# A shared expert split into column halves of 384 and 320, with one mixed gate/up tile

## The edit

The halves become 384 and 320 columns. The wide half has three full tiles. The narrow half has two full tiles and 64 columns over: its last 64 up columns and its last 64 gate columns stand side by side in the weight buffer and are one stationary tile of 128, so one set of 12 matmuls writes up to partitions 0 to 63 and gate to partitions 64 to 127 of one bank half. SiLU reads partitions 64 to 127 and writes 0 to 63. In the down projection the last 64 high rows and their 64 low rows are stacked in one tile of 128 rows, and the last 64 rows of the weights' high part are in it twice, so that two matmuls do what three did. Gate and up weights share one buffer; the staging buffers grow to 384 columns; three small buffers move and two are merged with others. The experts keep their 352 columns. The narrow half is the second of a chunk in the first eight jobs and the first of a chunk in the last eight.

```diff
+        HALF = [NF * P, 2 * F - NF * P]
+        MIX = HALF[1] - (NF - 1) * P
...
-            wh.append([sb(f"wh_g{i}", [P, KC, F], F32R), sb(f"wh_u{i}", [P, KC, F], F32R), sb(f"wh_d{i}", [P, NF, C], F32R)])
-            wl.append([sb(f"wl_g{i}", [P, KC, F], F32R), sb(f"wl_u{i}", [P, KC, F], F32R), sb(f"wl_d{i}", [P, NF, C], F32R)])
+            room = max(HALF[i], F)
+            for parts, name in ((wh, "wh"), (wl, "wl")):
+                ug = sb(f"{name}_ug{i}", [P, KC, 2 * room], F32R)
+                parts.append([ug[:, :, room:2 * room], ug[:, :, 0:room], sb(f"{name}_d{i}", [P, NF, C], F32R), ug, ug[:, :, HALF[1]:2 * HALF[1]]])
...
+            def weights(parts, e, width, i):
+                return parts[e][4 if i == 0 and width == HALF[1] else i]
...
-                        sp.dma_start(stg[i][:], w.rearrange("(k p) f -> p k f", p=P)).then_inc(s_stg[i], 16)
+                        columns = w.rearrange("(k p) f -> p k f", p=P)
+                        if i == 0 and w.shape[1] == HALF[1]:
+                            sp.dma_start(stg[i][:, :, 0:MIX], columns[:, :, HALF[1] - MIX:HALF[1]]).then_inc(s_stg[i], 16)
+                            sp.dma_start(stg[i][:, :, MIX:HALF[1]], columns[:, :, 0:HALF[1] - MIX]).then_inc(s_stg[i], 16)
+                        else:
+                            sp.dma_start(stg[i][:, :, 0:w.shape[1]], columns).then_inc(s_stg[i], 16)
...
-                    sp.dma_start(stg[2][0:F - full * P, full, :], wd[full * P:F, :]).then_inc(s_stg[2], 16)
+                    for at in range(0, 2 * rest if rest == MIX else rest, rest):
+                        sp.dma_start(stg[2][at:at + rest, full, :], wd[full * P:full * P + rest, :]).then_inc(s_stg[2], 16)
...
+                    gate_at = MIX if j.mixed and f == NF - 1 else 0
                     act.wait_ge(gu_ps, NF * j.n + f + 1)
-                    nc.scalar.activation(sil[0:w, f, :], psum[0:w, f, 0:J], ACT.Silu).then_inc(sil_ready, 1)
+                    nc.scalar.activation(sil[0:w, f, :], psum[gate_at:gate_at + w, f, 0:J], ACT.Silu).then_inc(sil_ready, 1)
...
-                    tt(hr[0:w, f, :], sil[0:w, f, :], psum[0:w, f, J:2 * J], ALU.mult).then_inc(hr_ready, 1)
+                    up_at, low = (0, hh[j.e][w:2 * w, f, :]) if j.mixed and f == NF - 1 else (J, hl[j.e][0:w, f, :])
+                    tt(hr[0:w, f, :], sil[0:w, f, :], psum[0:w, f, up_at:up_at + J], ALU.mult).then_inc(hr_ready, 1)
...
+                    if j.mixed and f == NF - 1:
+                        for k in range(KC):
+                            for ww, xx in ((wh, xh), (wh, xl), (wl, xh)):
+                                ins = mm(psum[:, f, 0:J], ww[j.wp][3][:, k, f0:f0 + P], xx[j.xe][:, k, :],
+                                         start=(k == 0 and ww is wh and xx is xh), stop=(k == KC - 1 and ww is wl))
+                        ins.then_inc(gu_ps, 1)
+                        return
...
-                        for aa, ww in ((hh, wh), (hl, wh), (hh, wl)):
-                            ins = mm(psum[:, DN + t, :], aa[j.e][0:w, f, t * P:(t + 1) * P], ww[j.wp][2][0:w, f, :],
+                        three = ((hh, wh, w), (hl, wh, w), (hh, wl, w))
+                        if j.mixed and f == NF - 1:
+                            three = ((hh, wh, 2 * w), (hh, wl, w))
+                        for aa, ww, rows in three:
+                            ins = mm(psum[:, DN + t, :], aa[j.e][0:rows, f, t * P:(t + 1) * P], ww[j.wp][2][0:rows, f, :],
```

More of the change, by code:

```diff
@@ L913, in build @@
         NF = len(FT)
-        top = nc.sbuf_usable_end // 32 * 32 - 4 * (2 * KC * F + NF * C + C + P)
+        HALF = [NF * P, 2 * F - NF * P]
+        MIX = HALF[1] - (NF - 1) * P
+        assert 2 * MIX == P and NF == 3
+        top = nc.sbuf_usable_end // 32 * 32 - 4 * (2 * KC * HALF[0] + NF * C + C + P)
         assert end_b <= top
         where[0] = top
-        stg = [sb("stg_g", [P, KC, F]), sb("stg_u", [P, KC, F]), sb("stg_d", [P, NF, C])]
+        stg = [sb("stg_g", [P, KC, HALF[0]]), sb("stg_u", [P, KC, HALF[0]]), sb("stg_d", [P, NF, C])]
         rin = sb("rin", [E, C])
@@ L963, in _ @@
                         clear(2 * hp + e)
-                sp.dma_start(stg[0][:], A["sg"][:, 0:F].rearrange("(k p) f -> p k f", p=P)).then_inc(s_stg[0], 16)
-                sp.dma_start(stg[1][:], A["su"][:, 0:F].rearrange("(k p) f -> p k f", p=P)).then_inc(s_stg[1], 16)
-                full = F // P
+                sp.dma_start(stg[0][:], A["sg"][:, 0:HALF[0]].rearrange("(k p) f -> p k f", p=P)).then_inc(s_stg[0], 16)
+                sp.dma_start(stg[1][:], A["su"][:, 0:HALF[0]].rearrange("(k p) f -> p k f", p=P)).then_inc(s_stg[1], 16)
+                full = NF - 1
                 sp.dma_start(stg[2][:, 0:full, :], A["sd"][0:full * P, :].rearrange("(k p) c -> p k c", p=P)).then_inc(s_stg[2], 16)
-                sp.dma_start(stg[2][0:F - full * P, full, :], A["sd"][full * P:F, :]).then_inc(s_stg[2], 16)
+                sp.dma_start(stg[2][:, full, :], A["sd"][full * P:HALF[0], :]).then_inc(s_stg[2], 16)
                 sp.dma_start(rin[:], A["router"]).then_inc(s_r, 16)
@@ L1174, in build @@
         both = sb("both", [P, NT, E])
-        slots = sb("slots", [P, NT, E])
-        before_t = sb("before_t", [P, NT, E])
+        slots, before_t = ex, lg
+        le = sb("le", [P, RJOBS, E])
+        slot_f = sb("slot_f", [P, 2, NT])
+        gate = sb("gate", [P, 2, NT])
         upto = sb("upto", [P, E, E])
@@ L1216, in build @@
         base_more = sb("base_more", [P, E])
-        le = sb("le", [P, RJOBS, E])
         exp_of = sb("exp_of", [P, RJOBS])
@@ L1220, in build @@
         exp_i = sb("exp_i", [P, RJOBS], I32)
-        slot_f = sb("slot_f", [P, 2, NT])
         slot_i = sb("slot_i", [P, 2, NT], I32)
-        gate = sb("gate", [P, 2, NT])
         t16 = [sb(f"t16_{i}", [P, NT]) for i in range(6)]
@@ L1316, in __init__, with tile @@
                     self.x, self.xe, self.xn = x, xe, xn
+                    self.width = F if kind == "r" else HALF[wp]
+                    self.mixed = kind == "m" and wp == 1
+                def tile(self, f):
+                    return f * P, min(P, self.width - f * P)
             def router_buffer(c):
@@ L1369, in row_wise, with set_width, loads, split_parts @@
                 return buffer[:].rearrange("p f j -> p (f j)")[:, 0:F]
-            def split_rows(i):
+            def set_width(n):
+                if not isinstance(n, int) or 1 < n < LAST_SET:
+                    return F
+                return HALF[n % 2]
+            def loads(n, i):
+                one = 32 if i == 2 else 16
+                if i == 1:
+                    return one * (n + 1)
+                if not isinstance(n, int):
+                    return one * (n + 1) + 16
+                return one * (n + 1) + 16 * (n > 0) + 16 * (n >= LAST_SET)
+            def weights(parts, e, width, i):
+                return parts[e][4 if i == 0 and width == HALF[1] else i]
+            def split_parts(n, i):
+                w = set_width(n)
                 if i < 2:
-                    return [(slice(0, P), slice(0, KC))]
-                return [(slice(0, P), slice(0, F // P)), (slice(0, F % P), slice(F // P, NF))]
+                    return [(slice(0, P), slice(0, KC), slice(0, w))]
+                if w == F:
+                    return [(slice(0, P), slice(0, F // P), slice(0, C)), (slice(0, F % P), slice(F // P, NF), slice(0, C))]
+                return [(slice(0, P), slice(0, NF), slice(0, C))]
             def acc_row(c, t):
@@ L1394, in gate_up @@
                         sp.wait_ge(wlo_gu, 2 * (n - 1) + i + 1)
-                        sp.dma_start(stg[i][:], w.rearrange("(k p) f -> p k f", p=P)).then_inc(s_stg[i], 16)
+                        columns = w.rearrange("(k p) f -> p k f", p=P)
[4 more added lines that the diff above has]
+                            sp.dma_start(stg[i][:, :, 0:w.shape[1]], columns).then_inc(s_stg[i], 16)
                 def down_weights(n, wd):
                     sp.wait_ge(wlo_d, n)
-                    full = F // P
+                    full = NF - 1
+                    rest = wd.shape[0] - full * P
                     sp.dma_start(stg[2][:, 0:full, :], wd[0:full * P, :].rearrange("(k p) c -> p k c", p=P)).then_inc(s_stg[2], 16)
-                    sp.dma_start(stg[2][0:F - full * P, full, :], wd[full * P:F, :]).then_inc(s_stg[2], 16)
+                    for at in range(0, 2 * rest if rest == MIX else rest, rest):
+                        sp.dma_start(stg[2][at:at + rest, full, :], wd[full * P:full * P + rest, :]).then_inc(s_stg[2], 16)
                 def expert(r):
@@ L1417, in shared_gate_up @@
                 def shared_gate_up(n, u):
-                    gate_up(n, A["sg"][:, u * F:(u + 1) * F], A["su"][:, u * F:(u + 1) * F])
+                    mine = slice(0, HALF[0]) if u == 0 else slice(HALF[0], 2 * F)
+                    gate_up(n, A["sg"][:, mine], A["su"][:, mine])
                 def shared_down(n, u):
```

(35 more changed lines are left out.)

## The computation

```python
x = _layernorm(x + attention(x))                  # stage 1
x = _layernorm(x + causal_convolution(ctx, x))    # stage 2
# stage 3: E = 8, K = 2, D = 512, H = 352, HS = 704
gates = jax.nn.softmax(xf @ router_w.T, axis=-1)
topv, topi = lax.top_k(gates, K)
masked = jnp.zeros_like(gates).at[jnp.arange(n)[:, None], topi].set(topv)
masked = masked / (masked.sum(axis=-1, keepdims=True) + EPS)
def step(acc, p):
    wg_e, wu_e, wd_e, g_e = p
    y = _silu(xf @ wg_e) * (xf @ wu_e) @ wd_e
    return (acc + y * g_e[:, None], None)
routed, _ = lax.scan(step, jnp.zeros_like(xf), (wg, wu, wd, masked.T))
shared = _silu(xf @ sg) * (xf @ su) @ sd          # sg, su: (512, 704); sd: (704, 512)
x = _layernorm(x + routed + shared)
```

## Baseline

| What | Value |
|---|---|
| Median of three runs | 1063.37 us |
| Profiled execution's own time | 1061.71 us |
| Its span | 1059.8 us |
| TensorE matmul busy (PE) | 943.3 us, 89% |
| VectorE busy (DVE) | 759.3 us, 72% |
| ScalarE busy (ACT) | 465.6 us, 44% |
| GpSimd busy (POOL) | 312.4 us, 29% |
| Mean granted TensorE clock | 0.964 |
| Gate and up matmuls (L2068) | six groups of 384, 282 to 289 ns mean |
| Down matmuls (L2101) | three groups of 213 recorded, 390 to 394 ns mean |

### One profiled run, no edit

One profiled execution on the slowest core, in us unless ns is written; L12 is line 12 of the kernel. 1 busy time (PEld: TensorE's weight loads), 2 busy tenths in 40 slices (PEclk: granted clock), 3 DMA queues, 4 the chain that ended last, 5 costly groups with the idle time before them and its releaser, 6 DMA issues.

```text
span 1059.8 us, 18908 instructions
## 1 busy us (share of the span) xinstructions
PE 943.3 (89%) x6636; PEld 818.7 (77%) x6652; DVE 759.3 (72%) x1511; ACT 465.6 (44%) x747; POOL 312.4 (29%) x469
## 2 busy tenths in 40 slices
PE   0679999998984999999578989999999999999994
PEld 0567777777763877777467989999999999999994
DVE  6675887878655699999897552577667667665666
ACT  1525676656651300000255212466566666662332
POOL 2431233311331477777442056000000000005332
PEclk9959999999996999999789999999999999999998
DMA  8323444335501143434400055477888788845333
GB/s 319 75 58 69 103 101 101 90 92 140 140 1 44 50 128 110 129 112 128 140 28 1 2 208 203 150 244 244 290 264 281 257 261 279 248 161 167 120 120 119
DMA packets 80577, 153.17 MB, mean 145 GB/s; under 512 B 7576, under 2 KB 35352, under 8 KB 80512
## 3 DMA queue, kind: packets, MB, share of 16 engines
q1 hardware_dynamic: 73088, 129.23, 39.6%
q0 software_dynamic: 7424, 23.08, 7.3%
HBM read 98.06 MB, written 33.11 MB: 124 GB/s over the span
## 4 chain that ended last, share of the span: by engine, by line
PE 36%; DVE 8%; POOL 3%; issue 2%; ACT 1%; DMA 1%; POOLq 0%; ACTq 0%
PE psum L2068 19%; PE psum L2101 11%; POOL xg L1502 3%; PE psum L2079 3%; PE psum L1995 2%; DVE hl L1829 1%; DVE stats L1687 1%; DVE xs L1681 1%; DVE xl L1818 1%; PE psum L1987 1%; DVE n L1699 0%; DVE hr L1827 0%; ACT hh L1575 0%; DVE got L1871 0%; ACT xh L1544 0%
## 5 line engine op out<-in xcount | busy, mean ns | idle before, releaser
L1138 PE MATMUL psum<-kv,toep 128*128 128x288 f32 x640 | 155.4, 406 | 0.8 <-ACT cT L1036 0.8
L1138 PEld LDWEIGHTS psum<-kv,toep 128*128 128x128 f32 x640 | 121.6, 190 | 34.5 <-ACT cT L1036 1.0
L1511 POOL DMA_INDIRECT got<-yg,slot_i x32 | 32.6, 1018 | 343.4 <-DMA yg<-yout 301.8
L2068 PE MATMUL psum<-xh,wh_g 128*128 128x256 f32 (+1 forms) x384 | 111.1, 289 | 3.5 <-issue 3.5
L1575 ACT ACTIVATE hh<-hr 128x256 fp32r<-128x256 f32 (+1 forms) x96 | 40.2, 418 | 157.8 <-DVE hr L1827 157.8
L2068 PE MATMUL psum<-xl,wh_u 128*128 128x256 f32 (+1 forms) x384 | 108.7, 283 | 0.0
L2068 PE MATMUL psum<-xh,wh_u 128*128 128x256 f32 (+1 forms) x384 | 108.4, 282 | 0.0
L2068 PE MATMUL psum<-xl,wh_g 128*128 128x256 f32 (+1 forms) x384 | 108.3, 282 | 0.0
L2068 PE MATMUL psum<-xh,wl_u 128*128 128x256 f32 (+1 forms) x384 | 108.2, 282 | 0.0
L2068 PE MATMUL psum<-xh,wl_g 128*128 128x256 f32 (+1 forms) x384 | 107.8, 281 | 0.0
L2101 PE MATMUL psum<-wh_d,hh 128*128 128x512 f32 (+1 forms) x213 | 83.9, 394 | 0.0
(11 more groups left out here) (303 smaller groups left out, 2518.5 us busy)
## 6 DMA issues: line engine op xcount, KB each, us to landing
stg_g<-in_wg SPq DMA_DIRECT2D x23, 704.0 KB, 5.5
stg_u<-in_wu SPq DMA_DIRECT2D x23, 704.0 KB, 5.8
stg_d<-in_wd SPq DMA_DIRECT2D x23, 512.0 KB, 4.2
xg<-zero SPq DMA_DIRECT2D x32, 312.0 KB, 3.7
toep<-krow SPq DMA_DIRECT2D x32, 256.0 KB, 3.4
xrow<-xg SPq DMA_DIRECT2D x16, 512.0 KB, 4.9
yg<-yout SPq DMA_DIRECT2D x16, 512.0 KB, 5.7
qst<-hi SPq DMA_DIRECT2D x48, 128.0 KB, 2.4
```

What stands on the lines that cost most here:

```text
L1138: ins = mm(psum[:, 4 * e + lb, :].rearrange("p (b n) -> p b n", n=YROW)[:, :, 0:PAIRN], toep[e][:, d], kv[e][:, mb * B:(mb + 1) * B, :], s ...
L1511: nc.gpsimd.indirect_dma_start(out=got[i % 2][:, t, w, :], out_offset=None, in_=yg_rows, in_offset=bass.IndirectOffsetOnAxis(slot_i[:, w, ...
L2068: ins = mm(psum[0:w, f, i * J:(i + 1) * J], ww[j.wp][i][:, k, f0:f0 + w], xx[j.xe][:, k, :], start=(k == 0 and ww is wh and xx is xh), sto ...
```

## On the chip

The kernel needs nearly the same time, 0.34% less.

The kernel after took 1059.53 us (median of 18 runs, 1057.49 to 1066.66) against 1063.44 us for the kernel before (18 runs). The ratio is 0.9966, with a 95% interval of 0.9950 to 0.9982: 3.9 us faster, where 7.6 us were forecast, and just outside the forecast range. The profiled execution took 1058.33 us and its span is 1056.6 us, 3.2 us less than before.

What follows compares the result with a forecast made beforehand. TensorE was taken to bound the shared jobs where the change acts, except in three places. Gains of 0.5 + 1.9 + 7.1 = 9.5 us, less 2 us for the clock, left 7.5 us: 1055.8 us, range 1052.5 to 1059.5 us.

Steps and rivals of the forecast that it cites:

- 7.1 us: Last eight jobs: four mixed tiles (5.7 us) and three stacked down projections (1.4 us) ahead of 1029.21 us shorten the time.
- the point where VectorE's finish takes over: Last eight jobs: at 1029.21 us VectorE takes over the chain; the fourth stacked down projection behind it gives nothing.
- Two matmuls less: Stacked down projection in each of eight chunks: two matmuls fewer save 0.46 us of TensorE time.
- What comes ahead of the gathered rows: Before the rows land at 663.71 us: only the first narrow down projection moves the routing chain, by 0.46 us.
- about 5.2 us: Ahead of the gathered rows' landing: TensorE time saved that becomes waiting, except 0.46 us.
- The eighth job behind the gathered rows: Behind the landing: the eighth job's mixed tile and its down projection give 1.89 us.
- The mixed tile's term: Mixed gate and up tile in each of eight chunks: 12 matmuls fewer save 1.43 us of TensorE time.
- The deduction of 2 us: At the gathered rows: the wait grows from 0.41 to about 2.8 us, and the clock loss costs 2 us.

## Afterwards

### Why the prediction was wrong

The forecast was 1055.8 us, 7.6 us faster, with a range of 1052.5 to 1059.5 us. Measured were 1059.53 us, 3.9 us faster (ratio 0.9966, 0.9950 to 0.9982). The direction was right, the size was half.

**Main cause: in the last eight jobs VectorE and ScalarE set the pace once TensorE was a little faster, and 4.1 us came out of 7.1 us.** The prediction booked four mixed tiles and three stacked down projections there, ahead of the point where VectorE's finish takes over, as if TensorE set the pace up to that point. That step failed. One mixed tile and one stacked down projection, 1.9 us of the 7.1 us, lie ahead of VectorE's first weighted rows; 5.2 us were booked behind them. From these rows to its last addition from PSUM VectorE took 80.57 us before, with 3.7 us of waiting for TensorE in it, and 77.30 us after, with none: 3.3 us. Nothing that was then done to TensorE moved it: 77.34 us with faster down projections, 77.36 us with 6.9 us of its matmuls left out, where TensorE itself stood idle three times. Less work for VectorE (the second expert's rows weighted in 128 of 512 columns, beside 128-row down projections in the last jobs) moved it to 71.82 us and the kernel from 1059.86 to 1054.48 us. VectorE's direct waits for TensorE, 3.7 us, stood in the trace of before. That its waits for ScalarE's SiLU (7.8 us before, 8.1 us after), which themselves can wait for TensorE, would not shrink was shown only by the later runs.

The 1.9 us ahead of the first weighted rows gave 0.8 us. There too the chain of the kernel after names no TensorE: VectorE's preparation of the next down weights ended at 954.17 us (953.12 us before), SyncE issues the loads that wait for it and then the store of the last routed rows, at 955.11 us in place of 954.06 us, and on these rows VectorE's first weighted rows wait. So what the mixed tile saved ahead of them did not bring them forward.

**TensorE itself saved less than was booked.** Up to the matmuls behind the last down projection ahead of VectorE's finish it gained 4.2 us of the 7.1 us, and its result was there only 0.15 us before VectorE took it. The two limits nearly coincide. With TensorE's part alone mended (all 128 rows in the last eight jobs) the time stayed at 1059.86 us. VectorE's part alone, with 64-row matmuls left in, was not run; TensorE's 0.15 us suggest that it would have brought the last residual addition forward by hardly anything, and only what comes behind it.

**The stacked down projection saved nothing.** Two matmuls less were booked at 0.46 us. It took 4.34 us where 18 matmuls had taken 4.14 us, 0.2 us more. With all its matmuls at 128 rows it took 3.66 us. The failed step is the price of a matmul taken as independent of its neighbours. Going from 128 to 64 rows or back costs 0.15 to 0.17 us: with six matmuls of 64 rows in a row the starts inside it were 0.23 us apart, and the 18 took 4.43 us. By the Trainium skill, "TensorEngine Tiling (Array Packing)", section "Key Properties", a change of tiling mode drains TensorE, and its section "When to Use Tiling" puts row tiling at a contraction of at most 64 rows. The trace fits this: each change of the row count costs 0.15 to 0.17 us. That the mode changed here no run shows. The 96 rows of before, 18 matmuls in 4.14 us, showed no such cost.

**What comes ahead of the gathered rows was forecast to gain 0.5 us and lost 1.8 us.** The prediction let the first narrow down projection bring the routing forward by 0.46 us, and said that what is not on TensorE keeps nearly its size. That down projection took 4.35 us, 0.2 us more than before. The third shared job began 1.87 us later; 0.55 us of it was there already at 517 us, ahead of the changed work of the engines, which I take for variation. Of the rest, 1.1 us is one VectorE subtraction of 256 columns that lasted 3.66 us in place of 2.58 us, because GpSimd now splits the shared down weights in one instruction of 1536 elements where it had two, of 1024 and 512. Cut in two again, the subtraction took 2.54 us. By the Trainium skill, "SBUF — State Buffer", section "SBUF: two separate sides", the port pair that VectorE and GpSimd share goes to one of them for a whole instruction, and a VectorE operation with two SBUF inputs, as this one, is blocked while a GpSimd operation that reads SBUF has it. The trace agrees: the same subtraction takes 0.42 us where no GpSimd work runs. Put back alone, it did not show in the time (1059.94 us); so this part is shown for the hold and only argued for the kernel. (Ahead of the landing stand three mixed tiles and three stacked down projections, 5.7 us by the prediction's prices; its "about 5.2 us" is off, and the sum does not use it.)

**The eighth job behind the gathered rows gave 1.2 us, not 1.9 us.** The mixed tile gave its 1.4 us (12 matmuls in 1.44 us for 24 in 2.87 us), the stacked down projection cost 0.2 us. The mixed tile's term was right.

**The clock: the mechanism was right, its place was not.** The prediction let the wait for the gathered rows grow from 0.41 to 2.8 us and charged 2 us for a halved clock behind it. In the kernel after TensorE restarted behind the routing 1.9 us later (621.77 against 619.88 us) and the rows landed 1.8 us later, which leaves the wait as it is; two stacked downs had saved nothing, so it was 0.95 us and the clock stayed at 1.00. In the two runs with fast down projections in the first eight jobs it happened as described: 2.94 and 2.90 us idle, a clock of 0.50 behind it, 1.6 and 1.5 us lost, and medians of 1062.27 and 1063.70 us. With that speed taken out of the first eight jobs alone it was 1059.86 us, with 0.86 us idle and a clock of 1.00. The deduction of 2 us thus stood for a loss that did not occur, and hid part of the others.

Added up from the two traces, booked and measured:

| Stretch | Booked, us | Measured, us |
|---|---|---|
| Up to the transpose of the first gathered rows | 0.5 | -1.8 |
| From there to the end of the eighth job's down projection | 1.9 - 2.0 | 1.2 |
| The 23 routed jobs | 0 | -0.3 |
| The last eight jobs, up to the first weighted rows | 1.9 | 0.8 |
| From there to VectorE's last addition from PSUM | 5.2 | 3.3 |
| Sum | 7.5 | 3.2 |

### What to carry to other kernels

Before a saving on the busiest engine is summed to the end of the kernel, add up what the engine that consumes its results waits for it in that stretch. Here it was 3.7 us where 5.2 us were booked, and 3.3 us came. This bounds the gain only if that engine's waits for third engines do not hide one for the busiest; leaving out matmuls, as here, tells. A busy share of 100% on one engine does not say how close the next one is. Where row counts on both sides of 64 alternate, measure the alternation: here it was dearer than six matmuls of 64 rows in a row, and filling the tile up to 128 rows with a product that does no harm removed it. Time won ahead of a landing that does not move is not neutral, as the longer idle can halve TensorE's clock behind it: that cost 1.6 us in the trace, and the median with the first eight jobs made faster in this way was 2.4 us higher.

### What was not expected of the hardware

- A matmul of 64 rows between matmuls of 128 rows made steps of up to 0.43 us out of 0.23 us; of 96 rows, none.
- A lighter TensorE made a slower kernel: 1062.27 us with the narrow down projections of the first eight jobs at 3.66 us, 1059.86 us with them at 4.34 us. In the trace of the first the granted clock behind the gathered rows was 0.50, in the second 1.00. The intervals of their ratios (0.9981 to 1.0013 and 0.9954 to 0.9991) just meet. The clock accounts for 1.6 us; 1.2 us of the slower trace lie between its last routed down projection and VectorE's first weighted rows, and their cause stays open.
- The length of one GpSimd instruction, not of its whole work, set how long VectorE was held: 2.54 us with the work in two instructions, 3.66 us with it in one, though GpSimd's total was 3.75 us and 3.46 us.
